# One block for the first four attention stages, with the first feed-forward in float32 beside the second stage

## The edit

a0, a1, a2 and a3 become one block, so the pipeline runs from a1's last unit into a2's first; a group's side work is taken from its own stage's timetable. f0 is no longer a block. For each batch, one unit after a1's unit for it, four new kinds of side work do it: `fx` transposes x2 (steps 9, 10), `fh` makes and rectifies the hidden values (13, 15), `fy` makes the output and its moments for each of four token tiles (18 to 24), `fl` finishes the layer norm (19 to 25). The matmuls are plain float32 and read the raw weights; nothing is split. The last batch's f0 so lies beside a2's first unit. Buffers are shared to make room (mask integers with the context, swapped mask with the length tables, f0's operands with xs, o and oTn), and in a2's first unit the rows of the length penalty in `stacks` are set to zero by two more transfers a group.

```diff
-FEED = {"f0": Feed(D // P, masked=True), "f2": Feed(HB)}
+FEED = {"f2": Feed(HB)}
 ORDER = ["a0", "a1", "f0", "a2", "a3", "moe", "a4", "a5", "f2", "a6"]
 
-BLOCKS = [["a0", "a1"], ["f0"], ["a2", "a3"], ["moe"], ["a4", "a5"], ["f2"], ["a6"]]
+BLOCKS = [["a0", "a1", "a2", "a3"], ["moe"], ["a4", "a5"], ["f2"], ["a6"]]
...
+    out += [(9, "fx", -1, 0), (10, "fx", -1, 1), (13, "fh", -1, 0), (15, "fh", -1, 1)]
+    out += [(18 + 2 * qt, "fy", -1, qt) for qt in range(QT)] + [(19 + 2 * qt, "fl", -1, qt) for qt in range(QT)]
...
+RAW = {"a0": "f0", "a2": "moe", "a4": "f2"}
...
+            "fx": n == 1, "fh": n == 1, "fy": n == 1, "fl": n == 1,
             "wload": b == 1 and 1 <= n < len(ATT) - 1, "wscale": b == 2 and n < len(ATT) - 1,
-            "rawload": b == 2 and first and st != "a6"}.get(work, True)
+            "rawload": b == 2 and st in RAW}.get(work, True)
...
-        for t, work, ahead, n in timetable(ATT[int(stages[0][1:])]):
-            beside.setdefault(t, []).append((work, ahead, n))
+        for st in stages:
+            for t, work, ahead, n in timetable(ATT[int(st[1:])]):
+                beside.setdefault(t, []).append((st, work, ahead, n))
...
+            for of, work, ahead, n in beside.get(u * halves + h, []):
                 if work in ("oT", "stack", "split", "m", "mrows"):
-                    if there(4 * m + n):
+                    if of == stages[0] and there(4 * m + n):
                         yield (work, 4 * m + n, 0)
                     continue
                 k = m + ahead
                 if base <= k < end:
                     st, b = units[k - base]
-                    if wanted(work, ATT[int(st[1:])], st, b, st == stages[0]):
+                    if st == of and wanted(work, ATT[int(st[1:])], st, b):
...
+          "ot": "AAAA", "y": "DDDD", "mT": "AAAA", "fx": "AD", "fh": "AA", "fy": "DDDD"}
...
+        elif before in FEED:
...
+            ints = sb("ints", [P, QT, D], F32)
+            maski = ints[:, :, :].rearrange("p q d -> p (q d)").bitcast(I32).rearrange("p (q n) -> p q n", q=2)
...
+            swapped = sb("swapped", [P, 4 * S], F32)
+            maskS = swapped[:, :].bitcast(BF16).rearrange("p (m q n) -> p m q n", m=2, q=QT)
         if length:
-            cn = sb("cn", [P, QT, D], F32)
+            cn = ints
+            tables = swapped[0:8, :].rearrange("p (t k n) -> p t k n", t=2, k=KB)
+            pen, energy = tables[:, 0, :, :].bitcast(F32R), tables[:, 1, :, :]
...
+        x2T = xs[:, :, :].rearrange("p q d -> p (q d)").rearrange("p (k n) -> p k n", k=KB)
+        hT = [o[:, :, :].rearrange("p r d -> p (r d)"), oTn[:, :, :, :].rearrange("p r k n -> p (r k n)")]
...
+        def fresh(j):
+
+            m = j // 4
+            return length and not att[units[m][0]].length and att[units[m - 1][0]].length
...
+            if kind == "fl":
+                c_mean.mark("f0", j, n)
+                c_root.mark("f0", j, n)
+                c_centred.mark("f0", j, n)
+                c_done.mark("f0", j, n)
+                x_done["f0", units[j][1], n] = c_done.at("f0", j, n)
...
+                elif fresh(j):
+                    for t in range(2):
+                        sp.dma_start(stacks[ROW_PEN:P:64, 2 * u + t, 1, :].bitcast(F32), fixed[0:2, 0, :])\
+                            .then_inc(done, 16)
...
+                    if st == "a2":
+                        sp.wait_ge(*c_rD.at("fy", base + 7, QT - 1))
+                    load_feed(sp, RAW[st])
...
+                        pool.wait_ge(*c_ring.at("fh", j - 3, 1))
...
-                if kind == "ln":
+                if kind in ("ln", "fl"):
                     st, b, a, k = stage_of(j)
                     r = n % 2
-                    pool.wait_ge(*c_mean.at(j, n))
+                    key = (j, n) if kind == "ln" else ("f0", j, n)
+                    gamma, beta = (wrow[:, k, 2, :], wrow[:, k, 3, :]) if kind == "ln" else (wrowf[:, 1, :], wrowf[:, 2, :])
+                    if kind == "fl" and j == base + 4 and n == 0:
+                        pool.wait_ge(c_rawb, 32)
+                    pool.wait_ge(*c_mean.at(*key))
                     pool.tensor_tensor(ve[:, r, :], mv[:, r, 1:2], eps_of[a.eps], ALU.add)
                     pool.drain()
                     pool.tensor_tensor(rstd[:, r, :], ve[:, r, :], minus_half[:, 0:1], ALU.pow)\
                         .then_inc(c_root.sem, 1)
-                    pool.wait_ge(*c_centred.at(j, n))
-                    pool.tensor_tensor(xh[:, r, :], xh[:, r, :], wrow[:, k, 2, :], ALU.mult)
+                    pool.wait_ge(*c_centred.at(*key))
+                    pool.tensor_tensor(xh[:, r, :], xh[:, r, :], gamma, ALU.mult)
                     pool.drain()
-                    pool.tensor_tensor(tile(b, n), xh[:, r, :], wrow[:, k, 3, :], ALU.add).then_inc(c_done.sem, 1)
+                    pool.tensor_tensor(tile(b, n), xh[:, r, :], beta, ALU.add).then_inc(c_done.sem, 1)
...
+                if kind == "fx":
+                    if n == 0:
+                        pe.wait_ge(*c_done.at(j, QT - 1))
+                    for qt in range(QT):
+                        last = pe.transpose(out[:, qt * P:(qt + 1) * P], X[:, b * QT + qt, n * P:(n + 1) * P],
+                                            identf[:, :])
+                if kind == "fh":
+                    if n == 0:
+                        pe.wait_ge(c_raw, 16)
+                        pe.wait_ge(*c_rA.at("fx", j, 0))
+                        pe.wait_ge(*c_rD.at("fx", j, 1))
+                    for kb in range(KB):
+                        last = pe.matmul(out[:, :], raw[:, kb * D + n * P:kb * D + (n + 1) * P], x2T[:, kb, :],
+                                         start=(kb == 0), stop=(kb == KB - 1))
+                if kind == "fy":
+                    if n == 0:
+                        pe.wait_ge(*c_rA.at("fh", j, 1))
+                    for kb in range(KB):
+                        last = pe.matmul(out[:, 0:D], hT[kb][:, n * P:(n + 1) * P], raw[:, (KB + kb) * D:(KB + kb + 1) * D],
+                                         start=(kb == 0), stop=(kb == KB - 1))
...
+                if kind == "fx" and n == 0:
+                    act.wait_ge(*c_ring.at("fx", j, 0))
+                    act.activation(x2T[:, 0, :], bank("fx", j, 0)[:, :], ACT.Copy).then_inc(c_rA.sem, 1)
+                if kind == "fh":
+                    act.wait_ge(*c_ring.at("fh", j, n))
+                    if n == 0:
+                        act.wait_ge(c_rawb, 32)
+                    act.activation(hT[n], bank("fh", j, n)[:, :], ACT.Relu, bias=wcolf[:, n:n + 1], scale=1.0)\
+                        .then_inc(c_rA.sem, 1)
...
+                if kind == "fx" and n == 1:
+                    dve.wait_ge(*c_ring.at("fx", j, 1))
+                    dve.tensor_copy(x2T[:, 1, :], bank("fx", j, 1)[:, :]).then_inc(c_rD.sem, 1)
+                if kind == "fy":
+                    dve.wait_ge(*c_ring.at("fy", j, n))
+                    if n == 0:
+                        dve.wait_ge(c_rawb, 32)
+                    dve.tensor_tensor(junk[:, :], bank("fy", j, n)[:, 0:D], wrowf[:, 0, :], ALU.add)\
+                        .then_inc(c_rD.sem, 1)
+                    dve.drain()
+                    dve.scalar_tensor_tensor(out=y[:, n % 2, :], in0=junk[:, :],
+                                             scalar=keep[:, 0, b * QT + n:b * QT + n + 1], in1=tile(b, n),
+                                             op0=ALU.mult, op1=ALU.add)
+                    moments_of(n)
+                if kind in ("ln", "fl"):
                     r = n % 2
-                    dve.wait_ge(*c_root.at(j, n))
-                    dve.wait_ge(*c_done.at(j, n - 2))
+                    key = (j,) if kind == "ln" else ("f0", j)
+                    dve.wait_ge(*c_root.at(*key, n))
+                    dve.wait_ge(*c_done.at(*key, n - 2))
                     dve.tensor_scalar(xh[:, r, :], y[:, r, :], mv[:, r, 0:1], rstd[:, r, :], ALU.subtract,
                                       ALU.mult).then_inc(c_centred.sem, 1)
...
```

More of the change, by code:

```diff
@@ L82, with __init__ @@
 class Feed:
-    def __init__(self, hb, masked=False):
-        self.hb, self.masked = hb, masked
+    def __init__(self, hb):
+        self.hb = hb
         self.width = hb * P * 2 * KB
@@ L157, in timetable, with wanted @@
             (3 * h + 3 * step, "k", 2, 0)]
+    out += [(9, "fx", -1, 0), (10, "fx", -1, 1), (13, "fh", -1, 0), (15, "fh", -1, 1)]
+    out += [(18 + 2 * qt, "fy", -1, qt) for qt in range(QT)] + [(19 + 2 * qt, "fl", -1, qt) for qt in range(QT)]
     out += [(0, "wload", 0, 0), (1, "wscale", 0, 0), (2 * h + 3, "rawload", 0, 0)]
     return out
-def wanted(work, a, st, b, first):
+RAW = {"a0": "f0", "a2": "moe", "a4": "f2"}
+def wanted(work, a, st, b):
     n = int(st[1:])
@@ L193, in schedule @@
                 yield ("exp", j, h)
-            for work, ahead, n in beside.get(u * halves + h, []):
+            for of, work, ahead, n in beside.get(u * halves + h, []):
```

(74 more changed lines are left out.)

## The program it belongs to

```python
def _L0_xattn_ref(x, context, ...):
    mask0 = 1.0 - jnp.all(x == 0, axis=2, keepdims=True)
    z = _mha(x, x, Wq1, Wk1, Wv1, mask0, causal=True)         # a0, 16 heads of 16
    x1 = _layernorm(x + z, ln1_g, ln1_b)
    mask1 = 1.0 - jnp.all(x1 == 0, axis=2, keepdims=True)
    z = _mha(x1, context, Wq2, Wk2, Wv2, mask1, causal=False) # a1
    x2 = _layernorm(x1 + z, ln2_g, ln2_b)
    z = jnp.maximum(x2 @ fc1_w.T + fc1_b, 0.0) * mask0        # f0, 256 hidden columns
    z = (z @ fc2_w.T + fc2_b) * mask0
    return _layernorm(x2 + z, ln3_g, ln3_b)

def _L1_xattn_ref(x, encoder_output, tgt_mask, src_mask, ...):
    h = x + mha(rmsnorm(x), rmsnorm(x), rmsnorm(x), tgt_mask, ...)  # a2
    h = h + mha(rmsnorm(h), encoder_output, encoder_output, src_mask, ...)  # a3
    return h + moe_ffn(rmsnorm(h), ...)                        # moe
```

## Baseline

| | |
|---|---|
| median of 3 runs | 2907.93 us (2906.82 to 2912.08) |
| profiled execution | 2903.91 us |
| its span | 2902.1 us |
| PE busy | 2543.9 us (88%) |
| DVE busy | 1797.3 us (62%) |
| ACT busy | 1407.6 us (49%) |
| POOL busy | 753.1 us (26%) |
| mean granted TensorE clock | 0.929 |

### One profiled run, no edit

The page is one execution under the profiler, slowest core; times in us unless marked ns, Lnnn a source line. Parts: engine busy times, 40 slices in busy tenths (PEclk is TensorE's granted clock), DMA queues, the critical chain, the costliest instruction groups (busy, mean ns, idle before and its releaser), DMA issues. The chain is left out here.

```text
span 2902.1 us, 44468 instructions
## 1 busy us (share of the span) xinstructions
PE 2543.9 (88%) x16062; PEld 1408.3 (49%) x16062; DVE 1797.3 (62%) x4375; ACT 1407.6 (49%) x1935; POOL 753.1 (26%) x893
## 2 busy tenths in 40 slices
PE   5998988864799999998899997699999999685886
PEld 2444433323344444443789997234444344473543
DVE  2566777745577777774556774477777777343454
ACT  1444455541255555565347884155555555431333
POOL 3233333326211111110115664112222221123022
PEclk7999999987799999999799998699999999897999
DMA  5112222101232322320117775332322321001431
GB/s 168 47 47 67 54 68 61 47 1 15 76 89 68 104 68 71 90 69 11 59 59 210 219 219 134 79 78 68 109 66 63 92 64 43 1 1 28 101 82 47
DMA packets 103345, 220.82 MB, mean 76 GB/s; under 512 B 19144, under 2 KB 35400, under 8 KB 101848
## 3 DMA queue, kind: packets, MB, share of 16 engines
q1 hardware_dynamic: 94296, 205.92, 26.1%
q0 software_dynamic: 8832, 12.06, 2.3%
HBM read 100.34 MB, written 12.58 MB: 39 GB/s over the span
## 5 line engine op out<-in xcount | busy, mean ns | idle before, releaser
L979 ACT ACTIVATE probT_a<-scores 128x1024 f32<-128x1024 f32 (+3 forms) x832 | 785.2, 950 | 692.1 <-PE scores L832 428.4
L1069 DVE CUSTOM_DVE_ANT_0 ring<-ring,maskb_a 128x512 f32<-128x512 f32 x1024 | 681.1, 720 | 191.7 <-PE ring L850 153.4
L850 PE MATMUL ring<-stacks_a 64*128 64x512 f32 (+7 forms) x1664 | 472.5, 416 | 78.4 <-DMA stacks_a<-fixed_a 22.7
L871 PE MATMUL outputs<-probT_a,V_a 128*32 128x512 f32 (+6 forms) x3328 | 446.6, 580 | 27.1 <-ACT probT_a L979 15.7
L1067 DVE TENSOR_REDUCE negm_a<-ring 128x1 f32<-128x512 f32 (+3 forms) x640 | 329.9, 563 | 163.8 <-PE ring L856 119.4
L811 PE MATMUL scores<-stacks_a 64*128 64x512 f32 (+7 forms) x1664 | 412.1, 476 | 0.0
L811 PEld LDWEIGHTS scores<-stacks_a 64*128 64x128 f32 (+1 forms) x1664 | 164.5, 186 | 428.5 <-issue 321.2
L850 PEld LDWEIGHTS ring<-stacks_a 64*128 64x128 f32 (+1 forms) x1664 | 239.2, 193 | 208.0 <-DVE negm_a L1069 80.8
L1113 DVE SCALAR_TENSOR_TENSOR parts_a<-ring,wcol,parts_a 128x512 fp32r<-128x512 f32 x112 | 84.1, 751 | 243.4 <-ACT parts_a L1017 243.4
L776 POOL TENSOR_SCALAR maskb_a<-maski_a 128x1024 bf16<-128x1024 int32 x32 | 116.5, 3640 | 453.5 <-DMA maski_a<-in_mask 423.9
L832 PE MATMUL scores<-maskT_a,identb 64*64 64x512 bf16 x1024 | 211.0, 402 | 0.0
(11 more groups left out here) (214 smaller groups left out, 3778.0 us busy)
## 6 DMA issues: line engine op xcount, KB each, us to landing
stacks_a<-parts_a SPq DMA_DIRECT2D x672, 128.0 KB
raw<-in_moew SPq DMA_DIRECT2D x92, 512.0 KB, 3.9
maski_a<-in_mask SPq DMA_DIRECT2D x32, 512.0 KB, 3.4
maskS_a<-maskT_a SPq DMA_DIRECT2D x32, 256.0 KB, 3.5
wt<-in_w SPq DMA_DIRECT2D x7, 1024.0 KB, 4.8
kvT_a<-in_ctxT SPq DMA_DIRECT2D x12, 512.0 KB, 3.3
stacks_a<-fixed_a SPq DMA_DIRECT2D x4, 1024.0 KB
wrow<-in_row SPq DMA_DIRECT2D x7, 512.0 KB, 6.1
```

What stands on the lines that cost most here:

```text
L850: last = pe.matmul(bank("S", j, n, e)[:, 0:w], Q[rows, g, qt * P:(qt + 1) * P], K[rows, g, 0:w], start=True, stop=not a.causal)
L871: last = pe.matmul(OB[x * slot:(x + 1) * slot, q0:S], V[:, m % 2, kb, c:c + slot], probT[:, kb % 2, x, q0:S], start=(kb == 0), stop=(kb == ...
L979: act.activation(probT[:, kb % 2, 2 * p:2 * p + 2, q0:S], scores_bank(j, n)[:, :, q0:S], ACT.Exp, bias=0.0, scale=-1.0).then_inc(c_exp.sem, 1)
L1069: least = dve.tensor_tensor_reduce(sc, sc, maskb[:, m % 2, qt, :], 1.0, BIG * 2, ALU.add, ALU.min, out)
```

## On the chip

Run time went down by 2.8%.

| | before | after |
|---|---|---|
| median | 2910.01 us (4 runs) | 2826.89 us (4 runs) |
| profiled execution / its span | 2903.91 / 2902.1 us | 2826.65 / 2824.8 us |
| PE busy | 2543.9 us (88%) | 2533.6 us (90%) |
| DVE busy | 1797.3 us (62%) | 1782.3 us (63%) |
| mean granted TensorE clock | 0.929 | 0.940 |

The ratio is 0.9724, 95% interval 0.9706 to 0.9741: faster by 75 to 86 us.

A forecast was written before the change was run, and what follows sets the result against it. The prediction took the kernel as bound by its pipeline of attention steps and, where that stands still, by block borders. 156 us leave and 90.5 come back, net 65.5: 2908 - 65 = 2843 us, range 2822 to 2868.

The forecast's parts named there:

- What leaves the path: Between a1's last exponential and a2's first: 158.4 us less one 2.3 us step, so about 156 us of border, drain, f0 block, refill.
- a1's end: a1's last 67 exponentials, 1.96 us each with nothing following, slow to 2.34 beside a2's preparation: 26 us more.
- a1's last output tiles beside a2's first unit: VectorE work formerly in the drain after a1 now lies beside a2's first unit: 8.5 us back.
- f0 as side work: Four batches beside attention: 14 us each, between 9.6 (full TensorE/VectorE overlap) and 18.1 (none); 56 us back.
- The sum: Net gain over the border between a1 and a2: 156 us leaving minus 90.5 us returning, 65.5 us.
- what comes back: Time returning to the path in a1's end and beside the attention units: 26 + 8.5 + 56 = 90.5 us.
- The way to a slower kernel: f0's side work stalls in-order engines, over 30 us a batch in waits; at 33 us, 2918 us; chance of slower 0.04.

## Looking back

### Why the prediction was right, and which term of it was mis-sized

The forecast was 2843 us, 65 us less than before; measured were 2827 us, 75 to 86 us less (ratio 0.9706 to 0.9741). The main cause is the border: with plain float32 alone in the old f0 block the time did not move (ratio 0.9997, 0.9979 to 1.0015), with f0 moved beside a1's units but the border between a1 and a2 kept the kernel took 2893 us (ratio 0.9951, 0.9932 to 0.9969), and only the merged block gives 2827 us (0.9724). So of about 80 us some 14 came with the move of f0 and some 66 more with the bridging of the border, which needs that move. The number format gave nothing in f0's own block; whether f0 could have moved without it, and at what price, no run shows.

**What leaves the path: 156 us forecast, 156.5 measured.** The forecast took the 158.4 us between a1's last exponential and a2's first less one step. After the change the distance is 1.9 us. The 158.4 were some 18 us of drain (a1's last weighted sums and output tiles, with nothing beside them), 68 us of f0 block and 72 us of refill (the preparation of a2's first unit). In the refill TensorE was busy for 45 of 72 us at a granted clock of 0.66. With the border kept and f0 beside a1, the gap was still 119 us, and the refill again 74 us at 0.64. The Trainium skill, page "TensorE: Matmul & The Clock Gate", section "What's actually happening", says that TensorE's throttled state of 1.2 GHz is the default and that activity releases it; the refill's clock agrees, and so does the steady part of a2 with its 1.00.

**a1's end: 26 us forecast, 23.4 measured.** The forecast was that a1's last units ran fast only because nothing was prepared beside them. With the merged block and no f0 at all, a1's third unit took 72.6 us instead of 67.1, and its fourth 72.0 us to the last exponential instead of 54.1: 5.5 + 17.9 = 23.4 us. So 72 us of visible refill became 23 us of side work. The forecast priced these units at a2's steady step of 2.34 us; with the side work in, but no f0, they took 72.6 and 73.9 us for 32 steps, 2.3 us a step.

**a1's last output tiles beside a2's first unit: 8.5 us forecast, 6.2 measured** (77.5 against 71.3 us without f0).

**f0 as side work: 14 us a batch forecast, 56 in all; measured 54.4**, as 12.6, 16.3, 14.2 and 11.3 us, from the merged kernel with f0 left out. The number was met, its reason was not. The reason given was that TensorE's and VectorE's work would overlap about half, with nothing put down for the clock. Over a1's last three units the kernel with f0 took 43.1 us more than the one without. Of these, 37.2 us are TensorE busy for longer (235.2 against 198.0 us) and 5.9 us are idle time. f0's own matmuls are 9.8 us a batch, 29.4 us for three, so some 8 us (an estimate) are other TensorE work that ran longer, at a clock of 0.92 against 0.96. So nearly all of TensorE's work was paid, and the rest is lower clock and waiting; that this comes to 14 us a batch is in part luck. The parts are paid differently. The transposes and the first product cost 4.8 us for 4.7 us more TensorE time in their group of heads. For the output tiles TensorE's work alone does not set the price: with half of f0's products left out, TensorE was busy for 12.5 us less in a1's last three units but waited 17.8 instead of 12.1 us for the row minima of VectorE.

**The sum: 65.5 us forecast, 72.5 measured in the stretch** from a1's second unit to a2's second (426.9 to 354.4 us). The mis-sized step is what comes back: 90.5 us were forecast and 23.4 + 6.2 + 54.4 = 84.0 came, each term a little less, mostly a1's end (2.6 us less) and the output tiles (2.3 us less). The rest of the difference, 3 to 13 us by the interval of the ratio and 5 us between the two profiled spans, lies in stretches that the change does not touch: a1 began 1.9 us sooner, and the part behind a3 was 2.5 us shorter. That part took 1529 to 1540 us over the kernels of this study, with the same work, so it is no effect that the runs can lay to the change.

**The way to a slower kernel** was that side work stalls the in-order engines at over 30 us a batch. It was 16.3 us at worst. A stall of this kind exists, though: over a1's last three units TensorE's longest wait for the row minima is 1.7 us with f0, 2.4 us with its products halved, 1.3 us without its moments and 0.8 us without f0, and the granted clock is 0.92, 0.93, 0.97 and 0.96. The timeline of the kernel after shows one, beside the first output tiles of a batch, first TensorE's rows and then VectorE's (`ss` is the sum of squares for a2's norm, side work too):

```profile
569.93 1.07 PE L910 MATMUL outputs<-probT_a,V_a 128*32 128x512 f32 x8
...
571.74 0.39 PE L889 MATMUL ring<-stacks_a 64*128 64x512 f32 x1
573.80 0.50 PE L889 MATMUL ring<-stacks_a 64*128 64x512 f32 x1 [1.67 <-DVE negm_a L1135]
574.39 0.70 PE L1006 MATMUL ring<-raw,o_a 128*128 128x256 f32 x2
574.93 0.67 PE L1006 MATMUL ring<-raw,oTn_a 128*128 128x256 f32 x2
575.53 1.93 PE L910 MATMUL outputs<-probT_a,V_a 128*32 128x512 f32 x8
```

```profile
571.12 0.43 DVE L1109 BATCH_NORM_STATS2 bn<-y 128x6 f32<-128x256 f32 x1
571.62 0.18 DVE L1111 BATCH_NORM_AGGREGATE mv<-bn 128x2 f32<-128x6 f32 x1
571.72 1.19 DVE L1162 TENSOR_REDUCE ss<-xs_a 128x4 f32<-128x1024 f32 x1
572.98 0.17 DVE L1164 TENSOR_SCALAR ms<-ss 128x4 f32<-128x4 f32 x1
573.06 1.28 DVE L1135 TENSOR_REDUCE negm_a<-ring 128x1 f32<-128x512 f32 x2
```

Before the row minima that TensorE waits for, VectorE does two pieces of side work in a row: the moments of f0's tile, and then the 1.19 us sum of squares for a2. After the wait the clock falls, and the eight matmuls of `outputs`, 1.07 us at full clock, take 1.93. Busy times from 572 to 596 us:

```profile
572.00:576.00 4.00, 2.23 (x10) 1.06 (x13) 2.26 (x4) 1.41 (x2) 2.63 (x2) 0.91 0.00 0
576.00:580.00 4.00, 3.97 (x15) 1.25 (x7) 2.69 (x6) 1.03 (x1) 2.43 (x5) 0.50 0.12 23
580.00:584.00 4.00, 3.05 (x9) 2.04 (x8) 3.75 (x10) 1.02 (x1) 2.18 (x4) 0.50 0.75 180
584.00:588.00 4.00, 4.00 (x26) 2.11 (x24) 2.83 (x7) 1.65 (x3) 0.74 (x2) 0.81 0.02 4
588.00:596.00 8.00, 7.49 (x39) 2.88 (x37) 5.49 (x10) 4.94 (x8) 1.46 (x2) 1.00 0.01 2
```

At the same place in the kernel without f0's moments the sum of squares still stands before the row minima, but TensorE's wait is shorter:

```profile
570.28 0.49 PE L889 MATMUL ring<-stacks_a 64*128 64x512 f32 x1 [0.94 <-DVE negm_a L1135]
```

There the clock stays at 1.00 in that group. With the products halved the wait there is 1.68 us, and the clock falls again (0.91 in the group). But a long wait does not always bring a fall. In the kernel after, in a2's first unit, this wait was followed by 12 us at 1.00:

```profile
753.78 0.40 PE L979 MATMUL ring<-identb,maskb_a 128*128 128x128 bf16 x4 [2.02 <-DVE negm_a L1137]
```

```profile
752.00:764.00 12.00, 9.78 (x68) 4.55 (x68) 10.31 (x31) 5.33 (x7) 4.91 (x9) 1.00 0.47 111
```

So part of f0's price is lower clock. How much is left open: the clock also falls without f0, at other places (its mean is 0.72 from 508 to 520 us of that kernel), and the kernel without moments had 0.97 in the profiled execution but a median time not to be told from the kernel after's by its interval (ratios to before 0.9712 and 0.9724). That the wait at 572 us made the clock fall is what the order of the rows and these three kernels suggest; no run changed it alone.

### What to carry to other kernels

A border between two pipelined blocks costs drain, refill and the low clock of both: here 66 us went with it, after 14 us for moving the feed-forward beside the attention. Price the bridging by the distance between the last step of one block and the first of the next, and give back what the fast drain had hidden; and price side work group by group: by the time of the busiest engine, here nearly all of TensorE's 9.8 us a batch, and above that by the waits and the lower clock that it brings where it stands in front of what that engine waits for.

### What the runs showed of the hardware

TensorE's clock falls to 0.50, 1.2 GHz, for some 10 us even in a running pipeline in which it is busy for nearly nine tenths (235 of 266 us), here after a wait of 1.67 us. With a wait of 0.94 us at the same place it did not fall, nor after one of 2.02 us later in the same kernel, so the length of one wait does not decide it. Identical work shows what such a fall costs. The second group of a1's first unit, in the kernel after and with f0's products halved, which begin only a unit later:

```profile
368.61:387.72 19.11, 17.81 (x81) 6.39 (x81) 12.45 (x23) 10.73 (x14) 11.05 (x18) 0.91 0.16 41
```

```profile
372.53:390.50 17.97, 16.41 (x81) 5.88 (x81) 12.37 (x23) 10.72 (x14) 11.08 (x18) 1.00 0.18 43
```

81 matmul records each, 0.91 against 1.00 of the clock, 1.14 us more.
